# High parts of the first table pieces pass through TensorE into PSUM, row numbers load ahead of W1, and the last second bias becomes a matmul

## The chip, the cores and the metric

The kernel runs on one core of one Trainium2 chip. The metric is the device time in microseconds (us) of one execution, taken as the median of several runs. An engine is named as in the profile: PE is TensorE, DVE is VectorE, ACT is ScalarE, POOL is GpSimd, SP is SyncE, which only issues DMAs here.

## The reference

A recommender's forward pass over 2048 samples, with 26 categorical fields and a title of 20 words each, all in float32.

```python
fm_first_order = first_tables[f_idx, idx] * Xv                 # (2048, 26)
emb = second_tables[f_idx, idx] * Xv[:, :, None]               # (2048, 26, 32)
sum_emb = jnp.sum(emb, axis=1)
fm_second_order = 0.5 * (sum_emb * sum_emb - jnp.sum(emb * emb, axis=1))
title_emb = jnp.sum(title_table[title_feature] * title_value[:, :, None], axis=1)
video_emb = video_feature @ video_W.T + video_b
deep_emb = jnp.concatenate([emb.reshape(B, F * E), title_emb, video_emb], axis=1)   # (2048, 896)
x = relu(deep_emb @ W1 + b1)                                   # 512
x = relu(x @ W2 + b2)                                          # 256
total = sum(fm_first_order) + sum(fm_second_order) + sum(x) + bias[0]
```

## The kernel before

The batch is cut into 16 tiles of 128 samples. Each engine runs its own program, written out by hand, and semaphores order them. Tiles 0 and 1 are unrolled, tiles 2 to 13 run in a loop of pairs, tile 14 is unrolled, and tile 15 (`last_tile`, `last_fields`) is worked in four shares of fields so that its end is short.

A row of the embedding table reaches SBUF in one of two ways. For 22 fields, POOL issues one indirect DMA per field and tile (`gather`, L390), which fetches 128 rows by the row numbers in `fslot`. For the last 4 fields, the "own" fields k = 0 to 3, the whole table of 12500 rows stays in SBUF, and PE picks rows by one-hot products (`candidates`, L766 and L767) with DVE finishing the pick (`look_up`, L560 and L565). Own fields 0 and 1 start with tile 1 and fields 2 and 3 with tile 2 (`FROM`); before that POOL gathers them too, so tile 0 has 26 gathers, tile 1 has 24, the others have 22, and tile 15 has 23: 359 in all.

The one-hot products run in the fp32r format, so each own table is kept as two parts, `own_high` (the table rounded to fp32r) and `own_rest` (what the rounding left). The table comes in 28 pieces of 128x462, seven to a field (`PIECES`). ACT writes the high part of piece n (`high_part`, L907) and DVE subtracts it from the piece (`subtract_high`, L521). The first 14 pieces (`EARLY`) are done in the prologue, the other 14 within tile 0, in runs of five, five and four (`split`). A piece waits in one of eight buffers, five of the later ones, borrowed from tiles that are not yet in use, and SP loads the next piece into a buffer when `rest_ready` says that the subtraction is done.

The title embedding is a weighted sum of 20 table rows, formed as one-hot products as well: DVE builds one-hots in four chunks per tile (`one_hots`, L509, L511, L514), PE multiplies them (`products`, L732), ACT copies the result (`weights`, L888), PE multiplies with the title table (`title`, L744), and ACT and PE fold it (`title_groups`, `fold_title`). A ring of two buffers ties chunk c to the products of chunk c-2.

A tile t is then scaled by DVE when its gathers have landed (`fields`, L586 and L588), transposed by PE (L806), copied by ACT, and goes through the first layer (L815) and the second (L823). DVE adds the second bias (`second_bias`, L572) and ACT sums the relu (`second_sum`, L912). PE works on the one-hot products of tile t+1 between these steps.

In several DVE operations one of the two operands is kept in PSUM, in the tile `beside` (a row of counting numbers, word parts, candidate numbers, field values). The subtraction L521 has both its operands in SBUF.

On SP all loads stand in one queue: indices, words, video features, the first five pieces, the title table, three more pieces, constants, W1, the remaining early pieces, W2 and the biases, and then `load_q`, the row numbers of the own fields, spread over all partitions from `q_rows` in device memory, where ACT wrote them.

Of the kernel before, what the change touches and what calls it, by code (L numbers as in the profile page):

```python
# [16 lines left out]
P = 128  # L17
TILES = B // P
# [28 lines left out]
Q = P  # L47
# [55 lines left out]
def build(nc, table, own_table, own_index, title_table, field_index, field_value, title_index, title_value, video_t, video_wt,  # L103
# [8 lines left out]
    with ctx:  # L112
# [68 lines left out]
        ident = sb("ident", [P, P])  # L181

        video_sb = weight[:, 0:TILES, :].rearrange("p (s u) n -> p s u n", s=2)
        vwt_sb = sb("vwt_sb", [P, E])
# [32 lines left out]
        pf = ps("pf", [P, BANK])  # L217
        pcand = pf[:, 0:CW]

# [51 lines left out]
        q_hot_ready = [sem(f"q_hot_ready{k}") for k in range(OWN)]  # L272
        apart_ready = sem("apart_ready")
        candidates_summed = [sem(f"candidates_summed{k}") for k in range(OWN)]
        cand_moved = sem("cand_moved")
# [28 lines left out]
        def _(sp):  # L304
# [12 lines left out]
            sp.dma_start(count16[:], counting_row).then_inc(word_constants_loaded, 16)  # L317
            sp.dma_start(own_row, own_index).then_inc(own_row_loaded, 16)
            sp.dma_start(video_sb, video_t).then_inc(video_loaded, 16)
            sp.dma_start(vwt_sb[:], video_wt).then_inc(video_loaded, 16)  # L320
# [14 lines left out]
            for n in range(5, EARLY_SLOTS):  # L335
# [4 lines left out]
            sp.dma_start(fvalue[:], field_value).then_inc(values_loaded, 16)  # L340
            sp.dma_start(ident[:], identity).then_inc(weights_loaded, 16)
            sp.dma_start(w1_sb[:, 0:KB - 1, :],
                         w1[0:(KB - 1) * P, :].rearrange("(k p) n -> p k n", p=P)).then_inc(weights_loaded, 16)
            for n in range(EARLY_SLOTS, EARLY):
                load_piece(n)
            sp.dma_start(w1_sb[0:FREST, KB - 1, :], w1[(KB - 1) * P:F * E, :]).then_inc(weights_loaded, 16)
# [17 lines left out]

            sp.wait_ge(q_written, 16)
            load_q(1, 1)
            load_q(2, 0)
# [16 lines left out]

        WEIGHTS = 9 * 16

# [29 lines left out]
        def _(dve):  # L416
# [100 lines left out]
            def subtract_high(n):  # L517

                k, j = PIECES[n]
                dve.wait_ge(high_ready, n + 1)  # L520
                nc.vector.tensor_tensor(own_rest[k][:, j, :], piece[SLOT_OF[n]], own_high[k][:, j, :],  # L521
                                        ALU.subtract).then_inc(rest_ready, 1)
# [45 lines left out]
            def second_bias(t, sums, summed, count):  # L568

                dve.wait_ge(summed, count)  # L570
                dve.wait_ge(deep_ready, t + 1)
                nc.vector.tensor_tensor(h2[:], b2_sb[:], sums, ALU.add).then_inc(h2_biased, 1)  # L572
# [65 lines left out]
            one_hots(0, 0, [3])  # L638
            for n in range(2, JS):
                subtract_high(n)  # L640
# [4 lines left out]
            own_one_hots(1, 1, 0)  # L645
            one_hots(0, 1, [0])
            for n in range(JS, EARLY):
                subtract_high(n)
            one_hots(0, 1, [1])
            dve.wait_ge(values_loaded, 16)  # L650
# [36 lines left out]

            dve.wait_ge(weights_loaded, WEIGHTS)
            for s in range(2):
# [25 lines left out]

            second_bias(TILES - 1, last_ph2, last_h2_summed, 1)
            dve.wait_ge(deep_ready, TILES + 1)
# [3 lines left out]
        def _(pe):  # L721
# [33 lines left out]
            def candidates(t, k, js):  # L755

                hot = q_hot[k % 2]

                if js[0] == 0:
                    pe.wait_ge(q_hot_ready[k], turn(t, k))  # L760
                    if isinstance(t, int) and t == FROM[k]:
                        pe.wait_ge(rest_ready, (k + 1) * JS)

                    pe.wait_ge(picked_ready, looked_up_ahead(t) + k + 1)
                for j in js:
                    nc.tensor.matmul(pcand, hot[:, j, :], own_high[k][:, j, :], start=(j == 0), stop=False)  # L766
# [24 lines left out]
            def tile(u, s):  # L791
                t = 2 * u + s

                before_last = isinstance(t, int) and t == TILES - 2
                own = own_of(t + 1)[0:OWN - 1] if before_last else own_of(t + 1)
                products(t + 1, 0)
                fold_title(t)
                candidates(t + 1, 0, A_STAGES[0])
                products(t + 1, 1)

                pe.wait_ge(scaled_ready, t + 1)
                pe.wait_ge(title_ready, t + 1)
                pe.wait_ge(h2_biased, t + 1)
                for k in range(KB):
                    n = min(P, F * E - P * k)
                    last = nc.tensor.transpose(pt[k // FPB][0:n, k % FPB, :], scaled[s][:, P * k:P * k + n], ident[:])  # L806
                    if k in (FPB - 1, KB - 1):
                        last.then_inc(transposed, 1)
                candidates(t + 1, 0, A_STAGES[1])

                for m in range(KH):
                    for k in range(KB):
                        if m == 0 and k in (0, FPB):
                            pe.wait_ge(xt_ready, 2 * t + (1 if k == 0 else 2))
                        last = nc.tensor.matmul(ph1[:, m, :], w1_sb[:, k, m * P:(m + 1) * P], xt[s][:, k, :],  # L815
                                                start=(k == 0), stop=(k == KB - 1))
                last.then_inc(h1_summed, 1)
                products(t + 1, 2)
                candidates(t + 1, 1, range(JS))
                products(t + 1, 3)  # L820
                pe.wait_ge(h1_ready, t + 1)
                for k in range(KH):
                    last = nc.tensor.matmul(ph2, h1[s][:, k, :], w2_sb[:, k, :], start=(k == 0), stop=(k == KH - 1))  # L823
                last.then_inc(h2_summed, 1)
                if 2 in own:
                    candidates(t + 1, 2, range(JS))
                title(t + 1, TITLE_STAGES[0])
                if 3 in own:
                    candidates(t + 1, 3, range(JS))
                title(t + 1, TITLE_STAGES[1])  # L830
                if before_last:
                    share_transposes(0)
                    share_transposes(1)

                    pe.wait_ge(share_xt_ready, 2)

            def last_tile():
# [8 lines left out]
                for n, (a, b) in enumerate(SHARES[1:], 1):  # L846
                    if n == len(SHARES) - 1:
                        share_transposes(n)
                    pe.wait_ge(share_xt_ready, n + 1)
                    share_first_layer(range(a, b), end=(n == len(SHARES) - 1))  # L850
                for k in range(KH):
                    pe.wait_ge(last_h1_ready, k + 1)
                    last = nc.tensor.matmul(last_ph2, h1[s][:, k, :], w2_sb[:, k, :], start=(k == 0),
                                            stop=(k == KH - 1))
# [7 lines left out]
            pe.wait_ge(video_ready, B // VCHUNK)  # L862
            for c in range(CHUNKS):
                products(0, c)
            pe.wait_ge(title_loaded, 32)
            title(0, range(HI))
            pe.wait_ge(weights_loaded, WEIGHTS)
            tile(0, 0)
# [8 lines left out]
        def _(act):  # L877
# [58 lines left out]
            def tile(u, s):  # L936
# [19 lines left out]
                def high_parts(a, b):  # L956
                    if isinstance(t, int) and t == 0:
                        for n in range(EARLY + a, EARLY + b):
                            high_part(n)

                if isinstance(t, int) and t == 0:
                    act.wait_ge(own_constants_loaded, 48)
                own_one_hots(t + 1, 1 - s, u + 1)
                high_parts(0, LATE_SLOTS)
                act.wait_ge(h1_summed, t + 1)
# [18 lines left out]
            def last_tile():  # L984
# [9 lines left out]
                for m in range(KH):  # L994
# [7 lines left out]
                                     accum_out=sq_of_sum[:, t:TILES]).then_inc(squared, 1)  # L1002
                second_sum(t)

# [9 lines left out]
            act.sem_inc(weight_copied, BANKS // 2)  # L1014

            act.wait_ge(word_constants_loaded, 32)
            nc.scalar.activation(square_s[0:Q, 0:PARTS - 1], wconst[:], ACT.Copy)
            act.wait_ge(video_loaded, 64)
# [6 lines left out]
            act.wait_ge(video_ready, B // VCHUNK)  # L1025
            for c, pieces in enumerate([range(0, 2), range(2, 6), range(6, 10), range(10, EARLY)]):
                weights(0, c)
# [4 lines left out]
                for n in pieces:  # L1032
                    high_part(n)
            title_groups(0)
            act.wait_ge(weights_loaded, WEIGHTS)
            tile(0, 0)
# [70 lines left out]
```

## Time and profile before

| what | value |
| --- | --- |
| median of 3 runs | 468.59 us (468.57 to 470.23) |
| the profiled execution | 468.1 us, of which the span from first to last instruction is 466.3 us |
| busy, share of the span | PE 425.6 us (91%), DVE 374.7 (80%), POOL 344.7 (74%), ACT 243.4 (52%) |
| granted TensorE clock, mean | 0.967 of full speed |
| DMA moved | 21.04 MB, mean 45 GB/s, most of it in the first 70 us |

The busy share of POOL counts the indirect DMAs alone. Between two of them the profile shows 0.30 us in which POOL waits for nothing that is visible ("issue"), so 74% is not slack.

### The profile page before, as it was taken

Reading aid. Unit: us, or ns where it says so; the run is one execution under the profiler, and the core shown is the slowest. Engines: PE = TensorE matmul, PEld = TensorE weight load, DVE = VectorE, ACT = ScalarE, POOL = GpSimd, SP = SyncE. Lnnn points to the kernel's source line nnn. Section 1 sums busy time; section 2 is a strip of 40 time slices with the busy share of each in tenths; the row PEclk is TensorE's granted clock in tenths of the full one; section 3 lists DMA queues with packets and bytes.
Section 4 is the critical chain, followed back from the end, with each engine's and each line's share of the span. In section 5 each row is a group of like instructions: output and inputs, shape, how many; then the busy total and the mean of one; then the engine's idle time right before and its main releaser. Section 6 shows DMA issues by size and latency. Waiting matters only on the chain.

```text
span 466.3 us, 13850 instructions
## 1 busy us (share of the span) xinstructions
PE 425.6 (91%) x5590; PEld 367.6 (79%) x5590; DVE 374.7 (80%) x636; ACT 243.4 (52%) x541; POOL 344.7 (74%) x363
## 2 busy tenths in 40 slices
PE   1456959999999999999999999999999999999996
PEld 0155848889898888988888798988979888897975
DVE  6939798689888798789977799877987979777733
ACT  1853966447272743717365372736627184562823
POOL 5787777777777777777777777777777777777771
PEclk9757997999999999999999999999999999999999
DMA  6984441211111111011111111121010211011110
GB/s 203 366 224 113 111 113 15 37 18 15 26 16 39 14 24 14 13 37 13 24 14 21 29 14 25 13 37 13 13 26 13 36 14 25 13 14 13 14 17 5
DMA packets 24344, 21.04 MB, mean 45 GB/s; under 512 B 8785, under 2 KB 23169, under 8 KB 24193
## 3 DMA queue, kind: packets, MB, share of 16 engines
q1 hardware_dynamic: 12608, 14.60, 10.4%
q0 software_dynamic: 11488, 6.09, 9.9%
q8 instruction: 16, 0.26, 0.2%
q10 hardware_dynamic: 224, 0.03, 0.0%
q14 instruction: 8, 0.06, 0.0%
HBM read 20.67 MB, written 0.02 MB: 44 GB/s over the span
## 4 chain that ended last, share of the span: by engine, by line
POOL 68%; issue 23%; PE 6%; DMA 1%; DVE 1%; ACT 1%; POOLq 0%; ACTq 0%
POOL rows L390 68%; PE pt L815 1%; PE pw L786 1%; PE pf L766 1%; PE pf L767 1%; PE pt L744 1%; DMA rows<-in_table,fslot 1%; PE pt L823 0%; DMA fbase<-in_field_base 0%; ACT h L996 0%; ACT xt L933 0%; PE pw L732 0%; DVE scaled L586 0%; PE pt L806 0%; PE pf L779 0%
## 5 line engine op out<-in xcount | busy, mean ns | idle before, releaser
L390 POOL DMA_INDIRECT rows<-in_table,fslot x359 | 344.5, 960 | 112.5 <-issue 109.2
L766 PE MATMUL pf<-own_high,q_hot 128*128 128x462 f32 x399 | 159.6, 400 | 0.7 <-DVE q_hot L550 0.7
L767 PE MATMUL pf<-own_rest,q_hot 128*128 128x462 f32 x399 | 150.5, 377 | 0.0
L888 ACT ACTIVATE weight<-pw 128x784 f32<-128x784 f32 x128 | 106.1, 863 | 39.6 <-PE pw L732 38.5
L815 PEld LDWEIGHTS pt<-xt,w_sb 128*128 128x128 f32 x840 | 97.3, 192 | 1.1
L815 PE MATMUL pt<-xt,w_sb 128*128 128x128 f32 x840 | 97.7, 277 | 0.0
L766 PEld LDWEIGHTS pf<-own_high,q_hot 128*128 128x128 f32 x399 | 76.5, 192 | 15.2 <-issue 5.5
L767 PEld LDWEIGHTS pf<-own_rest,q_hot 128*128 128x128 f32 x399 | 76.8, 193 | 7.8
L511 DVE TENSOR_TENSOR lo_hot<-lo,beside 128x2048 bf16<-128x2048 bf16 x64 | 77.6, 1212 | 0.0
L560 DVE SCALAR_TENSOR_TENSOR picked<-cand_of,ocand,pf 128x462 f32<-128x462 f32 x57 | 39.4, 691 | 30.8 <-PE pf L767 30.6
L896 ACT ACTIVATE title_sums<-pt 128x128 f32<-128x128 f32 x16 | 4.4, 276 | 105.8 <-PE pt L744 105.8
L565 DVE TENSOR_REDUCE rows<-picked 128x33 f32<-128x462 f32 x57 | 57.2, 1004 | 2.0
L744 PE MATMUL pt<-weight,ttable 128*32 128x128 f32 x1568 | 53.8, 284 | 3.8 <-ACT weight L888 3.8
L732 PEld LDWEIGHTS pw<-hi_part,lo_hot 60*128 60x128 bf16 x2048 | 31.5, 94 | 32.1 <-issue 12.3
L744 PEld LDWEIGHTS pt<-weight,ttable 128*32 128x32 f32 x1568 | 45.8, 114 | 12.9 <-issue 12.5
L732 PE MATMUL pw<-hi_part,lo_hot 60*128 60x49 bf16 x2048 | 38.9, 184 | 14.8 <-ACT weight L888 5.2
L550 DVE TENSOR_TENSOR q_hot<-q_row,beside 128x896 fp32r<-128x896 f16 x42 | 45.2, 1077 | 7.8 <-DMA q_row<-q_rows 7.8
L586 DVE TENSOR_TENSOR scaled<-rows,beside 128x832 f32<-128x832 f32 x15 | 15.3, 1021 | 28.8 <-DMA rows<-in_table,fslot 28.7
L509 DVE TENSOR_TENSOR hi_part<-key,beside 128x800 bf16<-128x800 bf16 x64 | 36.1, 563 | 1.6
L514 DVE TENSOR_TENSOR hi_part<-hi_part,beside 128x800 bf16<-128x800 bf16 x64 | 35.9, 561 | 0.0
L922 ACT ACTIVATE q_hot<-q_row,q_minus 128x128 fp32r<-128x128 f16 x105 | 32.1, 387 | 0.0
L823 PE MATMUL pt<-w_sb,h 128*128 128x256 f32 x120 | 29.9, 392 | 0.0
(111 smaller groups left out, 301.3 us busy)
## 6 DMA issues: line engine op xcount, KB each, us to landing
rows<-in_table,fslot POOLq DMA_INDIRECT x359, 2.3
piece<-in_own_table SPq DMA_DIRECT2D x10, 231.0 KB, 2.7
q_row<-q_rows SPq DMA_DIRECT2D x15, 128.0 KB
xt<-in_own_table SPq DMA_DIRECT2D x7, 231.0 KB
w_sb<-in_w SPq DMA_DIRECT2D x1, 1536.0 KB
h<-in_own_table SPq DMA_DIRECT2D x6, 231.0 KB, 4.7
weight<-in_video_t SPq DMA_DIRECT2D x1, 1024.0 KB, 5.0
scaled<-in_own_table SPq DMA_DIRECT2D x4, 231.0 KB
```

What stands on the lines that cost most here:

```text
L390: pool.indirect_dma_start(out=rows[s][:, f, :], out_offset=None, in_=table, in_offset=bass.IndirectOffsetOnAxis(ap=fslot[s][:, f:f + 1], a ...
L509: nc.vector.tensor_tensor(by_two(hi_part[c % RING]), pairs(key2, c, W), against(W), ALU.is_equal).then_inc(hi_hot_ready, 1)
L511: nc.vector.tensor_tensor(by_two(lo_hot[c % RING]), pairs(lo2, c, P), against(P), ALU.is_equal)
L550: nc.vector.tensor_tensor(q_hot[k % 2][:], q_row[s][:, k, :].unsqueeze(1).to_broadcast([P, JS, P]), q_of_p.unsqueeze(2).to_broadcast([P, J ...
L560: nc.vector.scalar_tensor_tensor(picked[:], cand_of[:].unsqueeze(2).to_broadcast([P, CAND, EA]), ocand[s][:, k:k + 1], pcand.rearrange("p ...
L565: nc.vector.tensor_reduce(rows[s][:, G + k, :], picked[:].rearrange("p c e -> p e c"), AXX, ALU.add).then_inc(looked_up, 1)
L732: last = nc.tensor.matmul(pw[:, 2 * half + i, n * HI:(n + 1) * HI], lo_hot[c % RING][words_of, g, :], hi_part[c % RING][words_of, g, 0:HI] ...
L744: last = nc.tensor.matmul(ptitle[g * E:(g + 1) * E, :], ttable[:, h, :], weight[:, h, :], start=(h < FPB), stop=(h >= HI - FPB))
L766: nc.tensor.matmul(pcand, hot[:, j, :], own_high[k][:, j, :], start=(j == 0), stop=False)
L767: last = nc.tensor.matmul(pcand, hot[:, j, :], own_rest[k][:, j, :], start=False, stop=(j == JS - 1))
L815: last = nc.tensor.matmul(ph1[:, m, :], w1_sb[:, k, m * P:(m + 1) * P], xt[s][:, k, :], start=(k == 0), stop=(k == KB - 1))
L888: nc.scalar.activation(weight[:, :, first_item:first_item + n * GI].rearrange("p h (n i) -> p i h n", i=GI), pw[:, 2 * half:2 * half + 2, ...
```

## The change

There are three edits, and what follows from them.

1. High parts of the 14 early pieces. ACT still writes `own_high`. PE then multiplies it by `pass_on`, an fp32r identity that ACT copies from `ident` at the start, into one of two PSUM regions `high_p`, which lie in `pt[0]` and `pf` (`move_high`). DVE subtracts this copy in place of the one in SBUF. A move waits for its high part and, from the third on, for the subtraction that used its PSUM region before. The 14 moves stand on PE between the products of tile 0 and before its title product. The 14 late pieces are as before. The first candidates of tile 1 wait for all early subtractions, as they use `pf`.
2. Order. `ident` loads with the first constants. Two early pieces, then `load_q(1, 1)`, then the other four pieces stand on SP ahead of W1. DVE's prologue is set in a new order, ACT's `own_one_hots(1, 1, 1)` moves out of tile 0 into the prologue, and the third and fourth group of high parts are cut at piece 8. The waits for the weights move to the places in tile 0 where the weights are first used.
3. Last tile. PE begins the sum of the second layer with `ident` times `b2_sb`, and ACT's relu reads PSUM; DVE's `second_bias` falls away there.

```diff
+        high_p = [pt[0][:].rearrange("p k n -> p (k n)")[:, 0:CW], pf[:, 0:CW]]
...
             sp.dma_start(own_row, own_index).then_inc(own_row_loaded, 16)
+            sp.dma_start(ident[:], identity).then_inc(ident_loaded, 16)
             sp.dma_start(video_sb, video_t).then_inc(video_loaded, 16)
...
-            sp.dma_start(ident[:], identity).then_inc(weights_loaded, 16)
+            for n in range(EARLY_SLOTS, EARLY_SLOTS + 2):
+                load_piece(n)
+            sp.wait_ge(q_written, 16)
+            load_q(1, 1)
+            for n in range(EARLY_SLOTS + 2, EARLY):
+                load_piece(n)
             sp.dma_start(w1_sb[:, 0:KB - 1, :],
                          w1[0:(KB - 1) * P, :].rearrange("(k p) n -> p k n", p=P)).then_inc(weights_loaded, 16)
-            for n in range(EARLY_SLOTS, EARLY):
-                load_piece(n)
...
-            sp.wait_ge(q_written, 16)
-            load_q(1, 1)
             load_q(2, 0)
...
-                dve.wait_ge(high_ready, n + 1)
-                nc.vector.tensor_tensor(own_rest[k][:, j, :], piece[SLOT_OF[n]], own_high[k][:, j, :],
+                if n < EARLY:
+                    dve.wait_ge(high_moved, n + 1)
+                    high = high_p[n % 2]
+                else:
+                    dve.wait_ge(high_ready, n + 1)
+                    high = own_high[k][:, j, :]
+                nc.vector.tensor_tensor(own_rest[k][:, j, :], piece[SLOT_OF[n]], high,
                                         ALU.subtract).then_inc(rest_ready, 1)
...
             one_hots(0, 0, [3])
-            for n in range(2, JS):
+            for n in range(2, 6):
+                subtract_high(n)
+            one_hots(0, 1, [0])
+            for n in range(6, 10):
                 subtract_high(n)
...
             own_one_hots(1, 1, 0)
-            one_hots(0, 1, [0])
-            for n in range(JS, EARLY):
+            one_hots(0, 1, [1])
+            for n in range(10, EARLY):
                 subtract_high(n)
-            one_hots(0, 1, [1])
...
-            second_bias(TILES - 1, last_ph2, last_h2_summed, 1)
             dve.wait_ge(deep_ready, TILES + 1)
...
-                        pe.wait_ge(rest_ready, (k + 1) * JS)
+                        pe.wait_ge(rest_ready, max(EARLY, (k + 1) * JS))
...
                     if n == len(SHARES) - 1:
+                        nc.tensor.matmul(last_ph2, ident[:], b2_sb[:], start=True, stop=False)
                         share_transposes(n)
...
-            for c in range(CHUNKS):
-                products(0, c)
+            def move_high(n):
+                k, j = PIECES[n]
+                pe.wait_ge(high_ready, n + 1)
+                if n > 1:
+                    pe.wait_ge(rest_ready, n - 1)
+                nc.tensor.matmul(high_p[n % 2], pass_on[:], own_high[k][:, j, :], start=True,
+                                 stop=True).then_inc(high_moved, 1)
+
+            pe.wait_ge(ident_ready, 1)
+            products(0, 0)
+            products(0, 1)
+            for n in range(0, 2):
+                move_high(n)
+            products(0, 2)
+            for n in range(2, 6):
+                move_high(n)
+            products(0, 3)
+            for n in range(6, EARLY):
+                move_high(n)
             pe.wait_ge(title_loaded, 32)
             title(0, range(HI))
...
-                second_sum(t)
+                act.wait_ge(last_h2_summed, 1)
+                nc.scalar.activation(h2[:], last_ph2, ACT.Relu, accum_out=deep[:, t:TILES]).then_inc(deep_ready, 1)
...
-            for c, pieces in enumerate([range(0, 2), range(2, 6), range(6, 10), range(10, EARLY)]):
+            for c, pieces in enumerate([range(0, 2), range(2, 6), range(6, 8), range(8, EARLY)]):
...
+            act.wait_ge(own_constants_loaded, 48)
+            own_one_hots(1, 1, 1)
             title_groups(0)
```

## Rows read from the trace of the kernel before

**Rows 1.** The page, part 4: shares of the chain that ended last.

```profile
POOL 68%; issue 23%; PE 6%; DMA 1%; DVE 1%; ACT 1%; POOLq 0%; ACTq 0%
```

**Rows 2.** One line, L390, from 71 to 458 us: ns min/median/max, then who waited.

```profile
L390 POOL DMA_INDIRECT rows<-in_table,fslot x310: 940/944/961, 70.6 to 456.5; - x155
...
  DVE scaled L586: 28.7, 14
```

**Rows 3.** Waits of PE from 76 us on: total us, times, longest.

```profile
PE pt L806 <- DVE weighted L588: 4.3, 13, 0.5
```

**Rows 4.** Timeline, POOL: start, us, engine, line, operation, [idle before].

```profile
23.16 3.30 POOL L390 DMA_INDIRECT rows<-in_table,fslot  x1 [0.30 <-issue]
...
36.76 1.27 POOL L390 DMA_INDIRECT rows<-in_table,fslot  x1 [0.30 <-issue]
...
38.33 1.35 POOL L390 DMA_INDIRECT rows<-in_table,fslot  x1 [0.30 <-issue]
...
39.98 1.35 POOL L390 DMA_INDIRECT rows<-in_table,fslot  x1 [0.30 <-issue]
...
53.01 1.03 POOL L390 DMA_INDIRECT rows<-in_table,fslot  x1 [0.30 <-issue]
...
67.74 1.35 POOL L390 DMA_INDIRECT rows<-in_table,fslot  x1 [0.30 <-issue]
```

**Rows 5.** Timeline, DVE, prologue and tile 0, same columns.

```profile
22.82 0.62 DVE L521 TENSOR_TENSOR own_rest<-xt,own_high 128x462 fp32r<-128x462 f32 x1
...
25.57 0.15 DVE L642 COPY beside<-q_of 128x7 f32<-128x7 f32 x1
...
33.48 1.09 DVE L550 TENSOR_TENSOR q_hot<-q_row,beside 128x896 fp32r<-128x896 f16 x1 [7.76 <-DMA q_row<-q_rows]
...
34.48 0.56 DVE L509 TENSOR_TENSOR hi_part<-key,beside 128x800 bf16<-128x800 bf16 x1
...
38.23 0.63 DVE L521 TENSOR_TENSOR own_rest<-xt,own_high 128x462 fp32r<-128x462 f32 x1
...
42.83 1.02 DVE L586 TENSOR_TENSOR scaled<-rows,beside 128x832 f32<-128x832 f32 x1
```

**Rows 6.** The page, part 5: busy us, mean ns of one, idle before.

```profile
L511 DVE TENSOR_TENSOR lo_hot<-lo,beside 128x2048 bf16<-128x2048 bf16 x64 | 77.6, 1212 | 0.0
```

**Rows 7.** Timeline, PE: title product, a candidate product, transposes of three tiles.

```profile
28.36 5.72 PE L744 MATMUL pt<-weight,ttable 128*32 128x128 f32 x98 [3.81 <-ACT weight L888]
...
39.50 0.59 PE L766 MATMUL pf<-own_high,q_hot 128*128 128x462 f32 x1
...
44.02 1.64 PE L806 MATMUL pt<-ident,scaled 128*128 128x128 f32 x7 [0.78 <-DVE weighted L588]
...
74.47 1.18 PE L806 MATMUL pt<-ident,scaled 128*128 128x128 f32 x7 [0.37 <-DVE weighted L588]
...
431.37 0.98 PE L806 MATMUL pt<-ident,scaled 128*128 128x128 f32 x7 [0.27 <-DVE weighted L588]
```

**Rows 8.** One stretch: us, busy of PE, PEld, DVE, ACT, POOL, PEclk, DMA, GB/s.

```profile
20.00:22.00 2.00, 1.03 (x32) 0.78 (x32) 2.00 (x4) 2.00 (x5) 1.39 (x3) 0.50 1.06 358
```

**Rows 9.** Timeline, SP: issue of a load.

```profile
29.05 0.91 SPq L312 DMA_DIRECT2D q_row<-q_rows  x2
```

**Rows 10.** Timeline of the tail: PE, DVE and ACT.

```profile
457.70 1.95 PE L786 MATMUL pw<-xt,w_sb 128*128 128x128 f32 x16
...
458.84 0.29 DVE L610 TENSOR_TENSOR scaled<-rows,beside 128x128 f32<-128x128 f32 x1 [2.22 <-DMA rows<-in_table,fslot]
...
459.48 0.27 PE L779 MATMUL pt<-ident,scaled 128*128 128x128 f32 x1
...
461.12 1.95 PE L853 MATMUL pf<-w_sb,h 128*128 128x256 f32 x8
...
463.26 0.42 DVE L572 TENSOR_TENSOR h<-b_sb,pf 128x256 f32<-128x256 f32 x1
...
463.71 0.42 ACT L912 ACTIVATE h<-h 128x256 f32<-128x256 f32 x1 [1.37 <-DVE h L572]
```

More of the change, by code:

```diff
@@ L181, in build @@
         ident = sb("ident", [P, P])
+        pass_on = sb("pass_on", [P, P], f32r)
         video_sb = weight[:, 0:TILES, :].rearrange("p (s u) n -> p s u n", s=2)
@@ L273, in build @@
         apart_ready = sem("apart_ready")
+        ident_loaded = sem("ident_loaded")
+        ident_ready = sem("ident_ready")
+        high_moved = sem("high_moved")
         candidates_summed = [sem(f"candidates_summed{k}") for k in range(OWN)]
@@ L383, in _ @@
             sp.wait_ge(out_written, 16)
-        WEIGHTS = 9 * 16
+        WEIGHTS = 8 * 16
         @block.gpsimd
@@ L568, in second_bias @@
             def second_bias(t, sums, summed, count):
+                if isinstance(t, int) and t == 0:
+                    dve.wait_ge(weights_loaded, WEIGHTS)
                 dve.wait_ge(summed, count)
@@ L686, in tile @@
                     look_up(t + 1, 1 - s, 3)
-            dve.wait_ge(weights_loaded, WEIGHTS)
             for s in range(2):
@@ L799, in tile @@
                 products(t + 1, 1)
+                if isinstance(t, int) and t == 0:
+                    pe.wait_ge(weights_loaded, WEIGHTS)
                 pe.wait_ge(scaled_ready, t + 1)
@@ L852, in last_tile @@
                     pe.wait_ge(last_h1_ready, k + 1)
-                    last = nc.tensor.matmul(last_ph2, h1[s][:, k, :], w2_sb[:, k, :], start=(k == 0),
+                    last = nc.tensor.matmul(last_ph2, h1[s][:, k, :], w2_sb[:, k, :], start=False,
                                             stop=(k == KH - 1))
@@ L862, in _ @@
             pe.wait_ge(video_ready, B // VCHUNK)
-            for c in range(CHUNKS):
-                products(0, c)
+            def move_high(n):
[16 more added lines that the diff above has]
+                move_high(n)
             pe.wait_ge(title_loaded, 32)
             title(0, range(HI))
-            pe.wait_ge(weights_loaded, WEIGHTS)
             tile(0, 0)
@@ L959, in high_parts @@
                             high_part(n)
+                if not isinstance(t, int) or t > 0:
+                    own_one_hots(t + 1, 1 - s, u + 1)
+                high_parts(0, LATE_SLOTS)
                 if isinstance(t, int) and t == 0:
-                    act.wait_ge(own_constants_loaded, 48)
-                own_one_hots(t + 1, 1 - s, u + 1)
-                high_parts(0, LATE_SLOTS)
+                    act.wait_ge(weights_loaded, WEIGHTS)
                 act.wait_ge(h1_summed, t + 1)
@@ L1014, in _ @@
             act.sem_inc(weight_copied, BANKS // 2)
-            act.wait_ge(word_constants_loaded, 32)
-            nc.scalar.activation(square_s[0:Q, 0:PARTS - 1], wconst[:], ACT.Copy)
+            act.wait_ge(ident_loaded, 16)
+            nc.scalar.activation(pass_on[:], ident[:], ACT.Copy).then_inc(ident_ready, 1)
             act.wait_ge(video_loaded, 64)
@@ L1033, in _ @@
                     high_part(n)
+            act.wait_ge(own_constants_loaded, 48)
+            own_one_hots(1, 1, 1)
             title_groups(0)
-            act.wait_ge(weights_loaded, WEIGHTS)
             tile(0, 0)
```

## The prediction

> **What bounds the kernel now.** I read the chain that ended last first [rows 1]: two thirds of it lie on POOL, and another 23% is "issue", which on POOL is the 0.30 us between two gathers. So the gathers set the time, not PE with its 91%. The view of the gather line shows how [rows 2]: from 71 us on, 310 gathers of 0.940 to 0.961 us each, none of them waiting for another engine, and 14 of the 15 fields operations (L586) waiting for what they bring. A gather and its gap are 0.944 + 0.30 = 1.25 us, so the 22 of a tile take 27.4 us, and tile 1 to tile 14 on PE are (431.37 - 74.47) / 13 = 27.45 us apart [rows 7]. The waits of PE say how close the next bound is [rows 3]: at the transposes, L806, it waits 4.3 us in all 13 tiles from tile 2 on, 0.33 us a tile. PE needs some 27.1 us a tile and could make up 4.3 us by tile 14, no more.
>
> Then I looked for what makes POOL late, in its timeline [rows 4]. Up to 70 us some gathers take longer. Beside the DVE timeline [rows 5] they fall into place. The five subtractions that begin at 22.82 us are followed by another instruction at 25.57, so one takes 0.55 us; the gather of 23.16 ends at 26.46, 0.89 us after the last of them. The gather of 38.33 began in the subtraction of 38.23, which gives way at 38.78, and ends 0.90 us after that. It looks as if a gather stands still near its start while a subtraction runs, and then needs its 0.9 us. Operations of DVE with one operand in PSUM don't do this: the 64 of L511, 1.21 us each, run in every tile [rows 6], and after 71 us no gather exceeds 0.961 us [rows 2].
>
> [...]
>
> **The early subtractions.** Their second operand moves to PSUM. Over 0.944 us, the four gathers that met them spent 2.36 at 23.16, 0.33 at 36.76, 0.41 at 38.33 and 0.41 at 39.98 [rows 4]: 3.51 us. All of it is on the path, as POOL waits for nothing afterwards. Bounds: 0, if something else stopped them, and 3.5. I take 3.5, as L511 is the nearest row. The late subtractions keep both operands in SBUF; five gathers met them, the first at 53.01 and the last at 67.74, for 1.41 us together. As tile 0 is laid out anew they meet others. Bounds: 1.4 us less, or more by a stall like that of 23.16, 2 us each in three runs. I take no difference.
>
> **The moves on PE.** [...] Move n+2 waits for subtraction n, so ACT, PE and DVE form a chain, but while DVE does one subtraction PE does the other region's move, so a subtraction grows from 0.55 to at most 0.7 us. The price lies elsewhere. PE's queue behind the moves is the title product of tile 0, and move 13 wants subtraction 11, which stands on DVE behind two sets of one-hots and the q one-hots. Counted on from 22.82 us: four subtractions to 25.4; a set of one-hots, 2.1 us (34.48 to 36.58 in the same timeline [rows 5]), to 27.5; four more subtractions to 30.2; the q one-hots, 1.1, to 31.3; one-hots to 33.4; two subtractions to 34.5. The title begins near 35.1 in place of 28.36 and takes 5.7 us at half clock [rows 7], to 40.8, or 3 us at full clock, to 38. Products, fold, four pairs of candidates and products again take 2.9 to 5 us, so the transposes of tile 0 come at 41 to 46 us, where they were at 44.02 [rows 7].
>
> That costs nothing at the end. With POOL 3.5 us ahead, the gathers of tile 1 allow its transposes at 74.47 - 3.5 = 71.0. PE came at 74.1 (0.37 idle [rows 7]) and is now between 71 and 76 less the waits that tile 0 loses (below). What it misses it makes up at 0.33 us a tile: any arrival at tile 1 up to 74.47 - 3.5 + 4.3 = 75.3 is hidden by tile 14.
>
> **The order.** DVE stood 7.76 us at 33.48 for `q_row` [rows 5], whose load SP issued at 29.05 only, behind W1 and the other weights [rows 9]. Now it goes out behind two pieces and the wait for `q_written`, near 22 to 24 us, and lands some 4.4 us later (29.05 to 33.48 before), by 29, ahead of the 30.2 at which DVE asks. So the 7.76 us go. Late next is PE's title (above); and DVE's fields of tile 0, which come to 36 from 42.83 by its own queue, then wait for their gathers, 26 x 1.25 + 3.7 + 2.3 = 38.5. SP's queue behind the new wait is four pieces, W1, W2, the biases, `load_q(2, 0)`, the words and the late pieces. The weights, 2.4 MB from about 26 us, need 7 us at 358 GB/s [rows 8] and are there by 35, before the first transposes at 41. ACT's q one-hots leave tile 0 (3 us there), so its high parts and DVE's late subtractions come earlier, which shortens PE's tile 0 by 1 to 4 us. `ident` delays the video load by one issue, 0.45 us, under the same cover. None of this moves POOL: its first gather wants only the index loads, which stay first. If the cover were gone (a kernel bound by PE), edit 2 would be worth what the moves cost.
>
> **The tail.** The last relu began at 463.71, behind DVE's bias at 463.26 [rows 10]. Now ACT can begin when the second layer ends, 461.12 + 1.95 = 463.07: 0.6 us earlier. The bias matmul is one of five in that sum, 1.95 / 4 = 0.49 us, and stands ahead of the transposes at 459.48. PE was busy until then, with DVE's scaled share there at 459.13, so nothing hides it, and everything behind moves by 0.49. Net -0.1 us; bounds -0.6 (hidden) and +0.1.
>
> **Sum.** -3.5 - 0.1 = -3.6 us, against the profiled execution's own 468.1 us (its span 466.3 and 1.8 around it): 464.5. The median is 0.49 us above that execution, so 465.0, or -0.77%. About 0.5%, 2.3 us here, is what a measurement can tell from no change, so faster means below 466.25.
>
> **The rivals.**
> - Late stall (0.17). A run of five late subtractions holds one gather through, as the run at 22.82 did: +2.0 us, 467.0. For it: tile 0 is laid out anew. Against: of nine gathers that met subtractions only one stood longer than one of them. Two such stalls would give 469.
> - The copies don't free POOL (0.08). If the 3.30 us had another cause, such as the loads at 358 GB/s around it [rows 8], POOL ends where it did: 468.5. Against it, the gather resumed within 0.01 us of where the others do. [...]
> - Slower (0.05). PE's title behind the moves, with `q_row` or the pieces late. It decides when tile 1's transposes come after 75.3; beyond 74.47 + 4.3 = 78.8 the end is later than before. With the waits taken off I count on about 71, so the prologue would have to lose 8 us more; at 10 us more, 81, the time is 468.5 + 2.2 = 470.7.
> - More gain (0.07). The late runs meet no gather and the bias is hidden: 463.1.
>
> **How the numbers follow.** The forecast has 0.63 and its own range of 464.2 to 465.8, from the tail's bounds and half the late extras. The range of 463.2 to 467.6 takes in the late stall and leaves out the 468.5 and 470.7 cases and some of the rest. Faster: 0.63 and 0.07, and 0.02 of short stalls, 0.72. Same: 0.23. Slower: 0.05.
>
> **What would show it.** In the profile after: no gather over 1.0 us while early subtractions run; the gather at 23.16 at 0.94 us; about 3.5 us less to POOL's last gather; L586 still waiting for gathers at tile 14; no DVE wait for `q_row`; the title product near 35 us; the last transposes 0.5 us later against the last gather. The prediction is wrong if POOL's gathers stay long, if the late runs grow to over 3 us, or if L806 of tile 14 no longer waits for DVE.

## The result and the profile after

The changed kernel takes 467.27 us (median of 17 runs, 466.92 to 468.68), the kernel before 469.62 (17 runs, 467.99 to 471.30, on the same chips). The ratio over all executions is 0.996, with a 95% interval of 0.9948 to 0.9973 (the two medians alone give 0.995): faster, but by 0.40% where 0.77% was forecast, and so inside what the prediction called the same. The 465.0 is missed by 2.3 us. The profiled execution of after is the longest of its 17, 468.68 us with a span of 466.9.

The chain that ended last, part 4 of the page after, still has POOL and its "issue" on top [rows 1]:

```profile
POOL 68%; issue 23%; PE 7%; DMA 1%; DVE 0%; ACT 0%; POOLq 0%; ACTq 0%; DVEq 0%
```

The timeline of DVE shows what was promised. The early subtractions (L535 now) read `pt` or `pf`, and between 30.20 and 30.39 there is no wait for `q_row` where 7.76 us stood [rows 5]:

```profile
22.84 0.63 DVE L535 TENSOR_TENSOR own_rest<-xt,pt 128x462 fp32r<-128x462 f32 x1
23.38 0.63 DVE L535 TENSOR_TENSOR own_rest<-h,pf 128x462 fp32r<-128x462 f32 x1
24.37 0.64 DVE L535 TENSOR_TENSOR own_rest<-scaled,pt 128x462 fp32r<-128x462 f32 x1 [0.36 <-PE pt L892]
...
30.20 0.16 DVE L661 COPY beside<-q_of 128x7 f32<-128x7 f32 x1
30.39 1.09 DVE L564 TENSOR_TENSOR q_hot<-q_row,beside 128x896 fp32r<-128x896 f16 x1
...
41.11 1.02 DVE L602 TENSOR_TENSOR scaled<-rows,beside 128x832 f32<-128x832 f32 x1 [4.81 <-DMA rows<-in_table,fslot]
...
63.03 1.20 DVE L535 TENSOR_TENSOR own_rest<-piece,own_high 128x462 fp32r<-128x462 f32 x2
```

The timeline of POOL beside it, after:

```profile
23.00 0.94 POOL L399 DMA_INDIRECT rows<-in_table,fslot  x1 [0.30 <-issue]
...
37.98 0.95 POOL L399 DMA_INDIRECT rows<-in_table,fslot  x1 [0.30 <-issue]
41.89 0.95 POOL L399 DMA_INDIRECT rows<-in_table,fslot  x1 [2.96 <-issue]
...
48.15 1.35 POOL L399 DMA_INDIRECT rows<-in_table,fslot  x1 [0.30 <-issue]
49.81 1.35 POOL L399 DMA_INDIRECT rows<-in_table,fslot  x1 [0.30 <-issue]
...
56.48 1.34 POOL L399 DMA_INDIRECT rows<-in_table,fslot  x1 [0.30 <-issue]
...
63.18 2.97 POOL L399 DMA_INDIRECT rows<-in_table,fslot  x1 [0.30 <-issue]
```

And the same place in the timeline of POOL before, the 28th and the 29th gather:

```profile
41.63 0.94 POOL L390 DMA_INDIRECT rows<-in_table,fslot  x1 [0.30 <-issue]
43.01 0.95 POOL L390 DMA_INDIRECT rows<-in_table,fslot  x1 [0.44 <-issue]
```

The gather of 3.30 us [rows 4] is one of 0.94 now, and from 18 to 40 us none exceeds 0.95. So the gain of 3.5 us was made: the 28th gather starts at 37.98 in place of 41.63. But the 29th, the third of tile 1, starts after 2.96 us of "issue" where 0.30 is usual (0.44 before), and in this execution one gather, 63.18, stood through a run of late subtractions that began at 63.03, as 23.16 did before.

A sum shows that these three things make up the difference at POOL's last gather. What a gather takes over 0.944 us, and a gap over 0.30, I call its extra. Each profile has early extras (the long gathers that start from 18 to 40 us), the extra of the gap ahead of the 29th gather, and late extras (to 71 us). The last column is the last gather's end less the three; the experiments in the lower rows are told below:

| profile | early | gap | late | last gather ends | less the three |
| --- | --- | --- | --- | --- | --- |
| before | 3.54 | 0.14 | 1.39 | 457.47 | 452.40 |
| before, again | 3.58 | 0.60 | 2.11 | 458.83 | 452.54 |
| after | 0 | 2.66 | 3.29 | 458.22 | 452.27 |
| after, again (control) | 0 | 2.67 | 2.12 | 457.44 | 452.65 |
| pieces_later | 0 | 2.42 | 1.81 | 456.72 | 452.49 |
| early_sbuf | 1.74 | 3.07 | 2.11 | 459.45 | 452.54 |
| late_psum | 0 | 2.65 | 0.10 | 455.23 | 452.48 |
| w1_early | 0 | 0.38 | 1.62 | 454.46 | 452.46 |
| w1_early_held | 0 | 0 | 1.63 | 455.02 | 453.39 |
| held_early_sbuf | 2.00 | 0 | 2.03 | 456.53 | 452.51 |
| tail_before | 0 | 2.59 | 1.64 | 457.64 | 453.41 |
| pool_shift | 0 | 2.58 | 1.26 | 457.34 | 453.50 |

The last column holds within 0.4 us in nine rows. In w1_early_held, tail_before and pool_shift it is some 0.9 us later: after 71 us their gathers start 1.251 to 1.252 us apart on average, those of the others 1.249, some 300 times over. These three ran on another chip, but so did ring_3k, which has 1.249; so the reason stays open.

Where the gap comes from shows in the order of the loads. Timeline of SP, after:

```profile
20.31 0.87 SPq L337 DMA_DIRECT2D piece<-in_own_table  x2
21.23 1.51 SPq L319 DMA_DIRECT2D q_row<-q_rows  x1
...
25.95 0.43 SPq L355 DMA_DIRECT2D w_sb<-in_w  x1
...
33.08 0.96 SPq L337 DMA_DIRECT2D piece<-in_own_table  x2
```

And by stage, after (length, busy time of PE, PEld, DVE, ACT and POOL, PE's granted clock, DMA share, GB/s):

```profile
18.00:21.00 3.00, 2.39 (x44) 1.49 (x46) 2.94 (x5) 2.98 (x6) 2.38 (x3) 0.57 0.21 38
26.00:33.00 7.00, 3.27 (x6) 1.24 (x5) 6.60 (x11) 6.94 (x16) 5.17 (x7) 0.50 0.96 307
33.00:41.00 8.00, 6.74 (x135) 5.45 (x135) 2.94 (x7) 0.78 (x2) 4.71 (x5) 0.63 1.11 304
```

SP now stands ahead of the weights until the pieces 8 and 9 have a buffer, which the first two subtractions set free (the wait for `rest_ready`): it issues nothing from 13.94 to 20.31. (Its wait for `q_written` costs nothing here, as `q_row` goes out right behind the two pieces, at 21.23.) Before, W1 went out at 14.37, ahead of that wait. While SP stands, the DMA engines have little to do (0.21 of them busy from 18 to 21 us; before, 1.06 at 367 GB/s). W1 comes at 25.95, the other weights and the late pieces behind it, and the engines are full to 41 us (1.11 from 33 to 41; before, 0.35 at 87 GB/s). The gathers of tile 0 share the engines (part 3 of the page after counts both queues over the same 16: q0, the gathers, with 9.9% of them, q1, the loads, with 10.5%) and land late: L602 waits 4.81 us for them. Why late gathers should hold up the *next* gather is what the experiments had to show.

PE and the tail, after. Timeline of PE, then of ACT:

```profile
34.81 0.72 PE L892 MATMUL pf<-own_high,pass_on 128*128 128x462 f32 x1
35.46 4.68 PE L760 MATMUL pt<-weight,ttable 128*32 128x128 f32 x98
...
43.32 0.98 PE L825 MATMUL pt<-ident,scaled 128*128 128x128 f32 x7
...
74.97 1.33 PE L825 MATMUL pt<-ident,scaled 128*128 128x128 f32 x5 [4.67 <-DVE weighted L604]
...
460.19 0.60 PE L868 MATMUL pf<-b_sb,ident 128*128 128x256 f32 x2
460.63 0.27 PE L796 MATMUL pt<-ident,scaled 128*128 128x128 f32 x1
...
464.25 0.38 ACT L1045 ACTIVATE h<-pf 128x256 f32<-128x256 f32 x1 [0.76 <-PE pf L874]
```

And the waits of PE from 76 us on, after, which answer to [rows 3]:

```profile
PE pt L825 <- DVE weighted L604: 2.7, 8, 0.5
```

### The profile page after: what moved, and what is told of

It reads as the page before. It is cut to its first block, busy times and chain, and to the rows that moved or that the text cites. A ratio compares the mean times of both kernels' runs of the same rounds, so it can differ in the third digit from the quotient of the medians.

```text
span 466.9 us, 13894 instructions
## 1 busy us (share of the span) xinstructions
PE 431.1 (92%) x5606; PEld 369.4 (79%) x5606; DVE 375.1 (80%) x635; ACT 243.0 (52%) x541; POOL 342.9 (73%) x363
## 3 DMA queue, kind: packets, MB, share of 16 engines
q1 hardware_dynamic: 12608, 14.60, 10.5%
## 4 chain that ended last, share of the span: by engine, by line
POOL 68%; issue 23%; PE 7%; DMA 1%; DVE 0%; ACT 0%; POOLq 0%; ACTq 0%; DVEq 0%
POOL rows L399 68%; PE pw L803 1%; PE pt L834 1%; PE pf L783 1%; PE pf L784 1%; PE pt L760 1%; DMA rows<-in_table,fslot 0%; PE pt L842 0%; DMA fbase<-in_field_base 0%; PE pf L874 0%; ACT xt L973 0%; PE pw L748 0%; DVE scaled L602 0%; PE pt L825 0%; PE pf L796 0%
## 5 line engine op out<-in xcount | busy, mean ns | idle before, releaser
L760 PE MATMUL pt<-weight,ttable 128*32 128x128 f32 x1568 | 52.8, 280 | 0.6 <-ACT weight L928 0.6
L760 PEld LDWEIGHTS pt<-weight,ttable 128*32 128x32 f32 x1568 | 44.8, 112 | 10.2 <-issue 9.0
L602 DVE TENSOR_TENSOR scaled<-rows,beside 128x832 f32<-128x832 f32 x15 | 15.3, 1021 | 32.3 <-DMA rows<-in_table,fslot 32.3
```

Of the source, the lines that this page charges most:

```text
L760: last = nc.tensor.matmul(ptitle[g * E:(g + 1) * E, :], ttable[:, h, :], weight[:, h, :], start=(h < FPB), stop=(h >= HI - FPB))
```

## The experiments

Theory A, after the result: the early gain is real, and the gap ahead of the 29th gather takes most of it back. Rivals: the gain never came from the PSUM operand; the gap belongs to a place in POOL's program and not to the loads; the moves or the tail cost more than was counted. All edits are on the kernel after. Kernels measured together are compared with each other, others by their ratio to the kernel before that was measured beside them. The gaps in the text are the whole idle time, with the usual 0.30. Where an expectation says 28th gather, it is the 29th.

**control**: the kernel after, unedited.

> The changed kernel as it is, once more, to see which of POOL's long waits stay from one execution to the next. If the gap of 2.96 us ahead of the gather at 41.89 belongs to the loads that fill the DMA engines there, it is there again, within a few tenths, at the same gather. If the 2.97 us gather at 63.18 is a matter of chance, it is gone or stands elsewhere, with 0.4 us or 2 us. The time should be some 2.0 us below the kernel before.

Measured 467.88 us (12 runs; before 468.81), ratio 0.9976 (0.9965 to 0.9988). The time is 0.93 us below before, where 2.0 was expected. The gap is there, 2.97 us; no late gather stood through a run, so that one belongs to single executions.

**pieces_later**: the late pieces wait until tile 0's title is summed.

```diff
             reload_words(1)
+            sp.wait_ge(title_summed, 1)
             for n in range(EARLY, len(PIECES)):
```

> The changed kernel, with the loads of the late table pieces held back until the title product of tile 0 is done (about 40 us). Theory: POOL's gap of 2.96 us ahead of its 28th gather is a wait for something that has to come through DMA engines that weights and late pieces keep full from 26 to 41 us; with the late pieces away they are free from about 38 us, the gap falls to 0.3 to 0.5 us, and the time falls by 2.2 to 2.5 us against the control. Rival: the gap has nothing to do with the loads, it stays near 3 us and the time stays with the control's, within 0.5 us.

Measured 467.03 us, 0.9948 (0.9928 to 0.9968). The gap shrank only to 2.72, so the theory missed; the rival missed too, as the time is 0.85 below control, of which the profiles show 0.25 in the gap and 0.31 in the late extras. Taking away the late pieces is not enough: the weights alone keep the engines full until 39.5 us (1.02 from 33 us on, 0.20 behind).

**early_sbuf**: all moves stay, but the early subtractions read the SBUF copy again.

```diff
                     dve.wait_ge(high_moved, n + 1)
-                    high = high_p[n % 2]
+                    high = own_high[k][:, j, :]
```

> The changed kernel, but the early subtractions read the high part from SBUF, as before; the moves through PE and all waits stay. Theory: the operand in PSUM is what frees POOL, so gathers that meet these subtractions (from 19.6 to 36.2 us) take 1.1 to 1.4 us, or 2 to 3.3 us where one stands through several; in all 1 to 3.5 us are lost by POOL's 28th gather, and the time rises by that. Rival: the new order alone did it; the gathers stay at 0.94 us and the time stays with the control's, within 0.5 us.

Measured 470.17 us, 1.002 (1.0006 to 1.0035), 2.29 above control beside it. Long gathers come back within the early subtractions, and only there. Timeline of POOL, early_sbuf:

```profile
22.02 0.94 POOL L399 DMA_INDIRECT rows<-in_table,fslot  x1 [0.30 <-issue]
23.26 1.65 POOL L399 DMA_INDIRECT rows<-in_table,fslot  x1 [0.30 <-issue]
25.21 1.24 POOL L399 DMA_INDIRECT rows<-in_table,fslot  x1 [0.30 <-issue]
26.76 0.94 POOL L399 DMA_INDIRECT rows<-in_table,fslot  x1 [0.31 <-issue]
```

The operand alone does it: order and moves are those of after. It is worth 1.74 us here and not 3.5, since no gather stood through four or five subtractions. In the new layout they come in twos, with 0.36 us of waiting for a move of PE between: the gather of 23.26 met a pair, whose second began at 23.45 and so gave way at 24.00; it ended 0.91 us after that, and the next subtraction began at 24.44 only. I take it that the pause let the gather go on, which no run tests. By these profiles some 1.8 of the 3.54 us would have gone with the operand still in SBUF. The gap grew by 0.40.

**late_psum**: the late subtractions take their second operand from PSUM as well (a constant in its place, so the low parts of own fields 2 and 3 are left out).

```diff
                     dve.wait_ge(high_ready, n + 1)
-                    high = own_high[k][:, j, :]
+                    high = beside[:, 0:1].to_broadcast([P, CW])
```

> The changed kernel, but the 14 late subtractions take one column of a PSUM tile in place of the high part, so the low parts of own fields 2 and 3 are not formed (left out of the result; same instruction, same size). Theory: every long gather of tile 0 (1.35, 1.35, 1.34 and 2.97 us in the first profile of the changed kernel) falls to 0.94 us; POOL gains 1.2 us where none stood through several subtractions, 3.3 us where one did, and the time falls by 1.2 to 3.3 us against the control. Rival: PE becomes the bound in tile 1 and takes the gain; then L825 stops waiting for DVE up to tile 14 and the time falls by less than 0.5 us.

Measured 465.86 us, 0.9933 (0.9918 to 0.9948), 2.02 below control; the late extras went from 2.12 to 0.10. The gap stayed, 2.95. So the late extras come from the same operand, and the gap does not.

**w1_early_held**: W1 goes back ahead of the pieces 8 and 9, and the late pieces wait as in pieces_later.

```diff
             sp.dma_start(fvalue[:], field_value).then_inc(values_loaded, 16)
+            sp.dma_start(w1_sb[:, 0:KB - 1, :],
+                         w1[0:(KB - 1) * P, :].rearrange("(k p) n -> p k n", p=P)).then_inc(weights_loaded, 16)
             for n in range(EARLY_SLOTS, EARLY_SLOTS + 2):
...
-            sp.dma_start(w1_sb[:, 0:KB - 1, :],
-                         w1[0:(KB - 1) * P, :].rearrange("(k p) n -> p k n", p=P)).then_inc(weights_loaded, 16)
...
             reload_words(1)
+            sp.wait_ge(title_summed, 1)
```

> The changed kernel with the large load of W1 back ahead of pieces 8 and 9 (in the pause of the DMA engines from 18 to 21 us) and the late pieces held until the title product is done. The DMA engines should be free from about 34 us to 41 us. Theory: POOL's gap (2.97 us in the control, ahead of the third gather of tile 1, the 29th in all) depends on how full the DMA engines are in the 5 us ahead of it or more; it falls to 0.3 to 0.5 us, and the time falls by 2.3 to 2.7 us against the control. Rival: the gap comes with that gather whatever the DMA engines do, and stays at 2.7 us or more.

Measured 465.69 us (before 469.53), 0.9912 (0.9897 to 0.9926). By stage, and in the timelines of DVE and POOL, w1_early_held:

```profile
18.00:21.00 3.00, 2.37 (x40) 1.48 (x42) 3.00 (x6) 2.73 (x6) 2.27 (x3) 1.00 1.05 369
...
33.00:41.00 8.00, 6.52 (x100) 5.35 (x100) 6.05 (x14) 0.99 (x2) 6.04 (x7) 1.00 0.25 39
```

```profile
38.08 1.02 DVE L603 TENSOR_TENSOR scaled<-rows,beside 128x832 f32<-128x832 f32 x1 [1.55 <-DMA rows<-in_table,fslot]
```

```profile
38.13 0.95 POOL L400 DMA_INDIRECT rows<-in_table,fslot  x1 [0.31 <-issue]
39.39 0.95 POOL L400 DMA_INDIRECT rows<-in_table,fslot  x1 [0.30 <-issue]
40.64 0.95 POOL L400 DMA_INDIRECT rows<-in_table,fslot  x1 [0.30 <-issue]
```

W1 fills the stretch from 18 to 21 us (1.05), the engines are nearly free from 33 to 41 (0.25), tile 0's fields start at 38.08 in place of 41.11, and the gap is gone. PE's granted clock differs as well (1.00 in both stretches; after, 0.57 and 0.63), but it isn't the cause: pieces_later has 1.00 too and keeps the gap, 2.72 us.

```diff
-    nc = bacc.Bacc("TRN2", target_bir_lowering=False, num_devices=1, dynamic_dma_scratch_size=4096)
+    nc = bacc.Bacc("TRN2", target_bir_lowering=False, num_devices=1, dynamic_dma_scratch_size=3072)
```

> The changed kernel with 3072 in place of 4096 bytes for the descriptors of POOL's gathers. Theory C: the gap is a wait for instructions, at a fixed place of POOL's program; it stays ahead of the 29th with 2.7 to 3.4 us, and the time stays with the control's, within 0.5 us.

Measured 500.0 us, 1.0649 (1.0624 to 1.0675). The gap moved from the 29th gather to the 22nd, and others came: the number sets how many gathers go out ahead of the gap, 21 here and 28 with 4096. What it is the size of, the runs don't show; "room" below means this number. Timeline of POOL, ring_3k (the 22nd gather, the 72nd and the 336th):

```profile
37.38 0.95 POOL L399 DMA_INDIRECT rows<-in_table,fslot  x1 [7.01 <-issue]
...
106.59 0.94 POOL L399 DMA_INDIRECT rows<-in_table,fslot  x1 [2.20 <-issue]
...
459.18 0.94 POOL L399 DMA_INDIRECT rows<-in_table,fslot  x1 [2.30 <-issue]
```

The gaps stand ahead of gathers 22, 48, 72, 94 and then every 22nd up to 336, 34.6 us over the usual 0.30 in all.

**pool_shift**: six instructions that nobody waits for at POOL's start; one run.

```diff
+            for _ in range(6):
+                pool.sem_inc(shifted, 1)
             for t in range(2):
```

> The changed kernel with six semaphore increments more at the start of POOL's program, where POOL waits anyway. Theory C (the gap is a wait for instructions at a fixed place of the program): the gap moves ahead by up to six gathers, to between the 23rd and the 28th. Theory R (room for descriptors) and any other that counts gathers: it stays ahead of the 29th.

Measured 467.93 us in one run; the gap, 2.88, is still ahead of the 29th gather. So its place goes by the count of gathers, not of instructions.

**tail_before**: the last second bias is DVE's again, by an addition, and the bias matmul is left out.

```diff
+            second_bias(TILES - 1, last_ph2, last_h2_summed, 1)
             dve.wait_ge(deep_ready, TILES + 1)
...
-                        nc.tensor.matmul(last_ph2, ident[:], b2_sb[:], start=True, stop=False)
...
```

> The changed kernel with the last second bias on DVE as before, and no bias matmul. By the prediction the matmul cost 0.49 us and saved 0.6, so the time is 0.1 us above the control's, at most 0.6 above and 0.1 below; in the profile the end of the last gather to the end of the span shortens by nothing that a run can show. Rival: the matmul costs more than it saves, and the time falls by 0.3 us or more.

Measured 468.72 us (before 469.53), 0.9983 (0.9971 to 0.9996), against 0.9976 of control: the intervals overlap. From the last gather's end to the span's end it is 8.76 us, as in control (before 8.83 and, in before_again, 8.77; after 8.68). Edit 3 is worth less than can be told.

**w1_early**: W1 alone is moved; the late pieces don't wait (the first and second hunk of w1_early_held).

> The changed kernel with the large load of W1 back ahead of pieces 8 and 9, and the late pieces not held back, so that they load from 33 to 38 us. Theory: POOL's gap ahead of the 29th gather lasts until the gathers just ahead of it have landed; with the DMA engines done some 3 us earlier than in the control it shrinks to 0.3 to 1.5 us, and the time is 1.5 to 2.6 us below the control's 467.9. Rival: the late pieces alone keep the gap; it stays at 2.7 us and the time within 0.5 us of the control's.

Measured 465.72 us (before 469.48), 0.9923 (0.9906 to 0.9940). Timeline of POOL, w1_early: the 29th gather.

```profile
39.76 0.95 POOL L399 DMA_INDIRECT rows<-in_table,fslot  x1 [0.68 <-issue]
```

The gap's extra is 0.38 where control has 2.67, with PE's granted clock as low as in after (0.64 from 33 to 41 us): the place of W1 is the cause. The wait of the late pieces takes off the 0.38 too, which the times can't tell.

**held_early_sbuf**: w1_early_held with the edit of early_sbuf.

> The kernel with W1 early and the late pieces held back, and the early subtractions reading the high part from SBUF. This measures the first edit with the gap away. Theory: gathers of 1.1 to 1.7 us come back between 19 and 36 us, 1.5 to 3.5 us in all, and the time rises by that over the 465.7 of the same kernel with the operand in PSUM. Rival: without the gap POOL has room to take it up, and the time rises by less than 0.5 us.

Measured 466.81 us, 0.9946 (0.9928 to 0.9964), 1.09 above w1_early beside it, and by the ratios to before 1.6 above w1_early_held, from which only the operand differs. With no gap the early operand still costs 2.00 us of long gathers in the profile and 1.1 to 1.6 in the times, at or below the lower end of the 1.5 to 3.5 expected.

**ring_3584**: the edit of ring_3k with 3584; one run.

> The changed kernel with 3584 bytes for the descriptors of POOL's gathers. With 3072 the gap came ahead of the 22nd gather and with 4096 ahead of the 29th, so room goes by some 146 bytes a gather; theory R then puts it ahead of the 25th here, near 33 to 34 us, and longer than 2.9 us, as DMA is full until 41 us.

Measured 472.76 us in one run, with 6.31 us ahead of the 25th gather, as expected, and 2.18 ahead of the 51st.

**before_again**: the kernel before, unedited; one run.

> The kernel before as it is, once more, for a second look at POOL. The gap ahead of the 29th gather should be small again (0.4 us in the first profile, at most 1), and the long gathers should come where subtractions run, 3 to 6 us of extra time in all, by another split over them.

Measured 469.43 us. The gather of 23.15 takes 3.29, the gap is 0.90 and the late extras 2.11 us. So 23.16 was no accident of one execution, and the late extras of before vary by 0.7 us.

**What the three rooms say.** With 4096, 3584 and 3072 the first gap is ahead of gather 29, 25 and 22, so 28, 24 and 21 gathers go out before it. If each takes the same of the number, an estimate from these three is between 3584 / 25 = 143.4 and 4096 / 28 = 146.3. One reading, inferred from these runs alone, gives the place of every gap in them: when the room is used up, POOL waits until all gathers issued so far for the tile of the *oldest* one have landed, and then has their room back. With room for 21, gather 22 waits for tile 0's first 21; 43 finds tile 0 landed and gets only the room of 22 to 26; 48 waits for tile 1's first 21 (27 to 47); then 72, 94 and each 22nd wait for the gather just issued, 2.10 to 2.30 us each, close to the median 2.4 us from issue to landing (part 6 of the page of ring_3k); tile 15, whose four shares are counted apart, has none. With room for 24 it gives 25 and 51. With room for 28 it gives only the 29th, which waits for tile 0's 26; later tiles have landed by the time they are asked for. The 29th bears it out: in all eight profiles in which it has a gap and L602 waits for tile 0's gathers, it starts 0.77 or 0.78 us after L602 does (41.11 and 41.89 in after). The gaps of 0.44 and 0.90 us in the two profiles of before stand at the same gather; so a sign of the wait was in the trace that the prediction read. The reading was not tried on a further size, and a larger room, which by it would take the gap away, was not tried either.

## Why the prediction missed

- **The bound** was right: POOL has 91% of the chain with its "issue", and L825 still waits for DVE in 8 of the tiles from 76 us on (13 before).
- **The early subtractions**: the mechanism was right, and so was the size of what went: extras of 3.54 us came to 0, and early_sbuf brings long gathers back by the operand alone. But in the new layout the operand alone is worth 1.74 to 2.00 us; the rest of the 3.54 would have gone with the layout, which the prediction didn't count on. The sentence "All of it is on the path, as POOL waits for nothing afterwards" is where the sum broke: POOL waits afterwards.
- **The failed step** is in "The order": "None of this moves POOL: its first gather wants only the index loads". The first gather does, the 29th does not. I followed the weights to their own deadline (there by 35, before the transposes), and put nothing on the gathers that share the engines with them: tile 0's fields were reckoned for 38.5, with a landing of 2.3 us. They came at 41.11 (38.08 in w1_early_held, where the engines are free). The 2.6 us by which the landing is late come back as the gap, 2.66 us over the usual where before had 0.14: the term of -3.5 is -3.5 + 2.5 = -1.0.
- **The moves on PE**: four subtractions take 2.63 us (22.84 to 25.47), 0.66 each, where at most 0.7 was forecast; title at 35.46 (35.1 forecast), 4.68 us long at a granted clock of 0.63 (before, 5.72 at 0.51), transposes of tile 0 at 43.32 (41 to 46), PE ready for tile 1 at 74.97 - 4.67 = 70.3 (about 71). All hidden, as argued. The wait for `q_row` went, and DVE asked for it at 30.39 (30.2).
- **The late subtractions**: "I take no difference" holds within the scatter. Extras were 1.39 and 2.11 in the two profiles of before; in the four profiles with after's loads and subtractions they are 3.29 (after), 2.12 (control), 1.64 (tail_before) and 1.26 (pool_shift). In after the late-stall rival happened (63.18, 2.03 us over). One profile of four has it, so it is hardly the reason for the median.
- **The tail**: the last transposes came 1.15 us later [rows 10] while the last gather ended 0.75 later, so 0.40 for 0.49, and the net from the last gather to the end is -0.15 (8.83 to 8.68), -0.07 in control, where -0.1 was forecast. By tail_before nothing of it can be told from zero.

The sum on the profiles of before and control is -3.54 + 2.53 + 0.73 = -0.28, and on the second profile of before -3.58 + 2.07 + 0.01 = -1.50; the medians say -0.93 for control and -2.35 for the first 17 executions. No one sum fits both, as the late extras change from execution to execution. That the gap is what is missing is shown by taking it away: w1_early is at 465.72, 0.7 us from the 465.0 that was forecast without it, and its ratio, 0.9923, is the forecast's -0.77%. That the 467.27 lies inside the range of 463.2 to 467.6 all the same is luck: the range was drawn to take in a late stall, and the gap filled it.

That a subtraction with both operands in SBUF holds gathers up is shown by the operand alone: late_psum is 2.02 us below control, early_sbuf 2.29 above it. Most of the late gathers that meet a subtraction are held up by some 0.41 us; which part of a gather waits isn't shown. A wait for one subtraction, 0.55 us, doesn't explain the gathers of 3.30, 3.29 and 2.97 us.

**What stays open.** Why 23.16 in before and 63.18 in after stood through a run while most gathers that met one waited for one or two subtractions; where the wait ahead of the 29th gather stands (in POOL's program or in the queue) and what the number that sets its place is the size of; and the tail, by time. The late subtractions with a true high part in PSUM, on top of w1_early, were not tried; its late extras of 1.62 us are what that could bring, as late_psum left 0.10.

The best version is w1_early, 465.72 us, with w1_early_held beside it: 0.8 to 0.9% under before, and below the kernel after by their intervals.

## What to carry to other kernels

When loads are moved later, ask not only whether they arrive in time, but what else is in flight on the same DMA engines then; here the gathers of tile 0, late by 2.6 us, held up the 29th by 2.66 us. An "issue" gap that is longer than its neighbours (here 2.96 us among 0.30) can be a wait that the profile doesn't name: count which instruction of its kind it stands ahead of, and change the resource that is counted. Put big loads that are ready to go ahead of a load that has to wait, for its buffer or for its data, unless that one is what the end hangs on.

## What the runs showed of the hardware

- With `dynamic_dma_scratch_size` at 4096, 3584 and 3072, 28, 24 and 21 gathers of 128 rows went out before POOL's first long gap, of 2.97, 6.31 and 7.01 us (control, ring_3584, ring_3k); an estimate from these is 143.4 to 146.3 of that number a gather. With 3072, one gather short of a tile's 22, there was a gap of 2.10 to 2.30 us, in place of 0.30, in each tile from the third to the fifteenth; with the longer gaps in the first two, the time was 500.0 us in place of 467.9 (ring_3k, pool_shift).
- Gathers issued while the DMA engines were full landed some 3 us later (fields of tile 0 at 41.11 in after, with 1.11 from 33 to 41 us, and at 38.08 in w1_early_held, with 0.25), although POOL issued them at the same pace (the 28th at 37.98 and 38.13).
- A subtraction with both operands in SBUF held a gather up, mostly by some 0.41 us; of the gathers that met a run of four or five of them, those of 23.16 in before, 23.15 in before_again and 63.18 in after were 2.36, 2.35 and 2.03 us longer. With one operand in PSUM none was held up (0.94 or 0.95 us throughout the early subtractions of after).
